# A three-layer interaction network on one core: field-and-band order of the layer-0 pairs, and running block totals of the direct parts

**Profile.** One profiled execution on the slowest core, in us unless ns is written; L12 is line 12 of the kernel. 1 busy time (PEld: TensorE's weight loads), 2 busy tenths in 40 slices (PEclk: granted clock), 3 DMA queues, 4 the chain that ended last, 5 costly groups with the idle time before them and its releaser, 6 DMA issues.

```text
span 2586.9 us, 32534 instructions
## 1 busy us (share of the span) xinstructions
PE 2476.9 (96%) x8896; PEld 1597.8 (62%) x8896; DVE 2244.9 (87%) x2042; ACT 1293.9 (50%) x1504; POOL 2130.7 (82%) x1303
## 2 busy tenths in 40 slices
PE   0599999999999999999999999999999999999998
PEld 0366666666666666666666666666666666666665
DVE  1599989899888989989899888989989899888986
ACT  1255545445455555545545455545545545455543
POOL 6698888888887888889888888988889888886654
PEclk9999999999999999999999999999999999999999
DMA  4757657566666647657566666647656666666631
GB/s 90 174 197 223 185 161 218 150 203 212 160 194 206 187 157 221 191 156 214 153 205 207 171 188 205 197 144 220 202 150 209 164 201 200 186 179 199 213 126 72
DMA packets 122575, 471.44 MB, mean 182 GB/s; under 512 B 26091, under 2 KB 58030, under 8 KB 82291
## 3 DMA queue, kind: packets, MB, share of 16 engines
q1 hardware_dynamic: 93520, 461.35, 58.6%
q0 software_dynamic: 19968, 5.15, 2.3%
q10 hardware_dynamic: 9059, 4.60, 0.7%
HBM read 463.34 MB, written 7.61 MB: 182 GB/s over the span
## 4 chain that ended last, share of the span: by engine, by line
PE 81%; DMA 10%; DVE 2%; POOL 2%; issue 2%; SPq 2%; ACT 1%; DVEq 0%; POOLq 0%; ACTq 0%
PE z_bank L864 31%; PE z_bank L840 15%; PE z_bank L877 15%; PE z_bank L879 14%; DMA x_bcast<-x0t_scratch 8%; PE xk L832 3%; PE side L896 2%; POOL gathered_x L434 2%; DMA x_stack<-x0t_scratch 1%; PE side L904 1%; DVE split_products L728 1%; DVE products L728 1%; ACT product_hi L574 1%; DMA x0t_scratch<-hid 0%; ACT direct L593 0%
## 5 line engine op out<-in xcount | busy, mean ns | idle before, releaser
L442 POOL TENSOR_TENSOR product_lo<-products,product_hi 128x1024 fp32r<-128x1024 f32 (+1 forms) x640 | 1522.6, 2397 | 288.0 <-ACT product_hi L574 276.4
L728 DVE TENSOR_TENSOR products<-xk,x_bcast 128x1024 f32<-128x1024 f32 x1024 | 1210.8, 1211 | 97.2 <-DMA x_bcast<-x0t_scratch 54.1
L574 ACT CAST product_hi<-products 128x1024 fp32r<-128x1024 f32 (+1 forms) x640 | 672.0, 1050 | 868.9 <-DVE products L728 839.5
L864 PE MATMUL z_bank<-products,w_whole 128*128 128x512 f32 (+2 forms) x2176 | 1026.0, 594 | 3.9 <-DVE products L728 3.7
L877 PE MATMUL z_bank<-product_hi,w_hi 128*128 128x512 f32 (+1 forms) x1920 | 853.9, 454 | 31.4 <-ACT product_hi L574 31.1
L840 PE MATMUL z_bank<-product_lo,w_hi 128*128 128x512 f32 (+1 forms) x1920 | 727.8, 460 | 2.2 <-POOL product_lo L442 2.2
L434 POOL DMA_INDIRECT gathered_x<-in_tbl,ids_now x624 | 601.9, 965 | 143.6 <-issue 129.3
L879 PE MATMUL z_bank<-product_hi,w_lo 128*128 128x512 f32 (+1 forms) x1792 | 704.7, 393 | 0.0
L864 PEld LDWEIGHTS z_bank<-products,w_whole 128*128 128x128 f32 (+2 forms) x2176 | 405.8, 189 | 313.8 <-issue 265.6
L840 PEld LDWEIGHTS z_bank<-product_lo,w_hi 128*128 128x128 f32 (+1 forms) x1920 | 355.6, 189 | 227.7 <-issue 129.5
L877 PEld LDWEIGHTS z_bank<-product_hi,w_hi 128*128 128x128 f32 (+1 forms) x1920 | 361.9, 189 | 189.3 <-issue 79.9
(11 more groups left out here) (34 smaller groups left out, 536.8 us busy)
## 6 DMA issues: line engine op xcount, KB each, us to landing
x_bcast<-x0t_scratch SPq DMA_DIRECT2D x256, 1024.0 KB, 9.6
x_pair<-x0t_scratch SPq DMA_DIRECT2D x128, 546.0 KB
x_bcast<-x0t_scratch SPq DMA_DIRECT2D x64, 768.0 KB
x_pair<-x0t_scratch SPq DMA_DIRECT2D x64, 468.0 KB
x_bcast<-x0t_scratch SPq DMA_DIRECT2D x64, 256.0 KB
x_stack<-x0t_scratch SPq DMA_DIRECT2D x192, 78.0 KB
gathered_x<-in_tbl,ids_now POOLq DMA_INDIRECT x624, 7.9
x0t_scratch<-x0t SPq DMA_DIRECT2D x16, 256.0 KB
```

The costliest lines, as they stand in the source:

```text
L442: nc.gpsimd.tensor_tensor(product_lo[0:r, at, 0:group.n, :], product_of(i, group, group.c, group.n), product_hi[0:r, at, 0:group.n, :].bit ...
L574: nc.scalar.copy(product_hi[0:r, at, 0:group.n, :], product_of(i, group, group.c, group.n))\
L728: last = nc.vector.tensor_tensor(product_of(i, group, c, n), a.unsqueeze(1).broadcast_to([r, n, COLS]), b, ALU.mult)
L864: last = nc.tensor.matmul(z_now, w_whole[0:r, place[which, c], :], product_of(i, group, c, 1)[:, 0, :], start=(c == 0), stop=(ends and lat ...
```

**Timings so far.**

| what | before |
|---|---|
| time, median of 3 runs (lowest to highest) | 2586.16 us (2585.62 to 2587.59) |
| the profiled execution's own time | 2588.73 us |
| its span in the trace | 2586.9 us |
| TensorE busy | 2476.9 us, 96% |
| VectorE busy | 2244.9 us, 87% |
| GpSimd busy | 2130.7 us, 82% |
| ScalarE busy | 1293.9 us, 50% |
| DMA queue of the loads, share of 16 engines | 58.6%, 461.35 MB |
| chain that ended last | TensorE 81%, DMA 10%, VectorE 2% |
| first pairs: first issue, first product of layer 0 | 67.8 us, 83.0 us |

**Reference program.**

```python
x0 = xk = inputs                      # [2048, 39, 16]
for idx, (W, b) in enumerate(params): # 128 outputs each
    z = relu(einsum('bhd,bkd,hks->bsd', x0, xk, W) + b[None, :, None])
    if idx != n_layers - 1:
        xk = z[:, :64, :]
        direct.append(z[:, 64:, :])
    else:
        direct.append(z)
logit = sum(concatenate(direct, axis=1), axis=-1)
h = concatenate([logit, dense_ctx], axis=1)
h = maximum(h @ W_top1 + b_top1, 0.0)
h = maximum(h @ W_top2 + b_top2, 0.0)
y = h @ W_top3
```

**Patch.** The layer-0 pairs of field f and band r, which were on partition 39r + f, are put on partition 3f + r. The three transfers of `x0_pair` for a tile become one with 117 partitions of 7 chunks (the third band had 6), and the three of `x0_stack` become one; the scratch has one repeated field more, and the layer-0 weights are laid out to fit, with zeros for the spare chunk of the third band. The direct parts, each of which VectorE reduced over its four dimensions into a slot of its own (128x128), are added into running totals of 128x512 for the block; the totals are reduced over the dimensions when the logits are formed. The first tile's layer-2 part is written into its total by ScalarE, and the first two tiles' parts of layers 0 and 1 are added in one step, so that a block has three adds of either kind instead of four reduces.

```diff
-BAND_CHUNKS = (PAIR_CHUNKS, PAIR_CHUNKS, DELTAS - 2 * PAIR_CHUNKS)
-LAST_PAIR_ROWS = (DELTAS - BANDS * (PAIR_CHUNKS - 1)) * FIELDS
-WRAPPED = DELTAS - 1 + FIELDS
+SPARE_BAND = BANDS - 1
+WRAPPED = BANDS * PAIR_CHUNKS - 1 + FIELDS
...
+SUMS_2 = TILES - 1
...
-    if layer == 0:
-        return LAST_PAIR_ROWS if c == PAIR_CHUNKS - 1 else PAIR_ROWS
-    return P
+    return PAIR_ROWS if layer == 0 else P
...
-        tile_sums_10 = sb("tile_sums_10", [P, TILES, P])
-        tile_sums_2 = sb("tile_sums_2", [P, TILES, P])
+        block_sum_10 = sb("block_sum_10", [P, COLS])
+        block_sum_2 = sb("block_sum_2", [P, COLS])
...
             def load_pair(i, q):
-                for r in range(BANDS):
-                    run = BAND_CHUNKS[r] * COLS
-                    band = x0_pair[r * FIELDS:(r + 1) * FIELDS, 0:BAND_CHUNKS[r], :].rearrange("p c n -> p (c n)")
-                    sp.dma_start(band, source(i, r * PAIR_CHUNKS, q, [[COLS, FIELDS], [1, run]]))\
-                        .then_inc(pair_loaded, 16)
-                    sp.dma_start(x0_stack[r * FIELDS:(r + 1) * FIELDS, :],
-                                 source(i, 0, q, [[COLS, FIELDS], [1, COLS]])).then_inc(pair_loaded, 16)
+
+                bands = [[COLS, FIELDS], [PAIR_CHUNKS * COLS, BANDS], [1, PAIR_CHUNKS * COLS]]
+                sp.dma_start(x0_pair[:, :, :].rearrange("p c n -> p (c n)"), source(i, 0, q, bands))\
+                    .then_inc(pair_loaded, 16)
+                sp.dma_start(x0_stack[:, :], source(i, 0, q, [[COLS, FIELDS], [0, BANDS], [1, COLS]]))\
+                    .then_inc(pair_loaded, 16)
...
-                part = slice(r * FIELDS, (r + 1) * FIELDS)
+                first = r * PAIR_CHUNKS
+                chunks = min(PAIR_CHUNKS, DELTAS - first)
+                part = slice(r, PAIR_ROWS, BANDS)
...
+            for w in (w0_sum, w0_swapped):
+                act.dma_start(w[SPARE_BAND:PAIR_ROWS:BANDS, PAIR_CHUNKS - 1, :], t["w0_none"])\
+                    .then_inc(cin_w_loaded, 16)
...
-            def direct_all(tile, q, contracted):
+            def direct_all(i, q, contracted):
                 act.wait_ge(product_used, contracted)
-                if not (isinstance(tile, int) and tile == 0):
-                    act.wait_ge(summed_2, tile)
-                nc.scalar.activation(direct_2[:, :], z_of(q)[:, :], ACT.Relu, bias=bias[2][:])\
+                if q == 0:
+                    if not is_first(i):
+                        act.wait_ge(logits_ready, i)
+                elif not (is_first(i) and q == 1):
+                    act.wait_ge(summed_2, SUMS_2 * i + (q - 1))
+                to = block_sum_2 if q == 0 else direct_2
+                nc.scalar.activation(to[:, :], z_of(q)[:, :], ACT.Relu, bias=bias[2][:])\
                     .then_inc(z_evac[2], 1)
...
-                nc.vector.tensor_reduce(tile_sums_10[:, q, :],
-                                        direct_10[:, q % 2, :].rearrange("p (d b) -> p b d", b=P),
-                                        AX.X, ALU.add).then_inc(summed_10, 1)
+                before = direct_10[:, 0, :] if q == 1 else block_sum_10[:, :]
+                nc.vector.tensor_add(block_sum_10[:, :], before, direct_10[:, q % 2, :])\
+                    .then_inc(summed_10, 2 if q == 1 else 1)
...
-                nc.vector.tensor_reduce(tile_sums_2[:, q, :], direct_2[:, :].rearrange("p (d b) -> p b d", b=P),
-                                        AX.X, ALU.add).then_inc(summed_2, 1)
+                nc.vector.tensor_add(block_sum_2[:, :], block_sum_2[:, :], direct_2[:, :]).then_inc(summed_2, 1)
...
-                for out, sums in ((logit_10, tile_sums_10), (logit_2, tile_sums_2)):
-                    last = nc.vector.tensor_reduce(out[:], sums[:, :, :].rearrange("p q b -> p b q"), AX.X, ALU.add)
+                for out, sums in ((logit_10, block_sum_10), (logit_2, block_sum_2)):
+                    last = nc.vector.tensor_reduce(out[:], sums[:, :].rearrange("p (d b) -> p b d", b=P), AX.X, ALU.add)
...
-                    if q > 0:
+                    if q > 1:
                         sum_2(i, q - 1)
-                    elif not first:
+                    elif q == 0 and not first:
                         sum_2(i - 1, TILES - 1)
                         logits(i - 1)
+                    if q == 1 and not first:
                         dve.wait_ge(logits_ready, i)
-                    sum_10(i, q)
+                    if q > 0:
+                        sum_10(i, q)
```

More of the change, by code:

```diff
@@ L494, in _ @@
             for r in range(BANDS):
-                chunks, first = BAND_CHUNKS[r], r * PAIR_CHUNKS
-                part = slice(r * FIELDS, (r + 1) * FIELDS)
+                first = r * PAIR_CHUNKS
+                chunks = min(PAIR_CHUNKS, DELTAS - first)
+                part = slice(r, PAIR_ROWS, BANDS)
                 act.dma_start(w0_sum[part, 0:chunks, :],
@@ L529, in _ @@
             act.wait_ge(w0_summed, 1)
-            act.dma_start(w0_sum[0:FIELDS, 0, :],
+            act.dma_start(w0_sum[0:PAIR_ROWS:BANDS, 0, :],
                           bass.AP(t["w0_h_wrapped"].tensor, 0, [[(FIELDS + 1) * SIZE, FIELDS], [1, SIZE]]))\
@@ L562, in stack @@
             def stack(tile):
-                act.wait_ge(pair_loaded, 16 * 2 * BANDS * (tile + 1))
+                act.wait_ge(pair_loaded, 16 * 2 * (tile + 1))
                 nc.scalar.copy(x0_stack_now[:, :], x0_stack[:]).then_inc(stack_ready, 1)
@@ L647, in before_first @@
                         if not (first and q == 0):
-                            direct_all(tile - 1, q - 1, number(i, first_layer[0]))
+                            direct_all(i if q > 0 else i - 1, (q - 1) % TILES, number(i, first_layer[0]))
                         if q == 1 and not first:
@@ L683, in _ @@
             work(BLOCKS - 1, last=True)
-            direct_all(TILES * BLOCKS - 1, TILES - 1, number(BLOCKS - 1, LAST[-1][-1]) + 1)
+            direct_all(BLOCKS - 1, TILES - 1, number(BLOCKS - 1, LAST[-1][-1]) + 1)
             evac_h1(BLOCKS - 1, BLOCKS)
@@ L691, in _ @@
         def _(dve):
[L692 to L697, removed]
+            dve.wait_ge(cin_w_loaded, 16 * (2 * BANDS + 2 + 2 * (2 * PIECES + 1)))
+            nc.vector.tensor_add(w0_sum, w0_sum, w0_swapped).then_inc(w0_summed, 1)
             dve.wait_ge(w0_diag_loaded, 16)
@@ L759, in sum_10 @@
                 dve.wait_ge(z_evac[1], TILES * i + q + 1)
-                nc.vector.tensor_reduce(tile_sums_10[:, q, :],
-                                        direct_10[:, q % 2, :].rearrange("p (d b) -> p b d", b=P),
-                                        AX.X, ALU.add).then_inc(summed_10, 1)
+                before = direct_10[:, 0, :] if q == 1 else block_sum_10[:, :]
+                nc.vector.tensor_add(block_sum_10[:, :], before, direct_10[:, q % 2, :])\
+                    .then_inc(summed_10, 2 if q == 1 else 1)
             def sum_2(i, q):
                 dve.wait_ge(z_evac[2], TILES * i + q + 1)
-                nc.vector.tensor_reduce(tile_sums_2[:, q, :], direct_2[:, :].rearrange("p (d b) -> p b d", b=P),
-                                        AX.X, ALU.add).then_inc(summed_2, 1)
+                nc.vector.tensor_add(block_sum_2[:, :], block_sum_2[:, :], direct_2[:, :]).then_inc(summed_2, 1)
             def logits(i):
                 dve.wait_ge(summed_10, TILES * (i + 1))
-                dve.wait_ge(summed_2, TILES * (i + 1))
+                dve.wait_ge(summed_2, SUMS_2 * (i + 1))
                 if not is_first(i):
                     dve.wait_ge(h1_ready, i)
-                for out, sums in ((logit_10, tile_sums_10), (logit_2, tile_sums_2)):
-                    last = nc.vector.tensor_reduce(out[:], sums[:, :, :].rearrange("p q b -> p b q"), AX.X, ALU.add)
+                for out, sums in ((logit_10, block_sum_10), (logit_2, block_sum_2)):
+                    last = nc.vector.tensor_reduce(out[:], sums[:, :].rearrange("p (d b) -> p b d", b=P), AX.X, ALU.add)
                 last.then_inc(logits_ready, 1)
-            dve.wait_ge(pair_loaded, 16 * 2 * BANDS)
+            dve.wait_ge(pair_loaded, 16 * 2)
             dve.wait_ge(stack_ready, 1)
@@ L789, in work @@
                     if next_zeroth:
-                        dve.wait_ge(pair_loaded, 16 * 2 * BANDS * (tile + 2))
+                        dve.wait_ge(pair_loaded, 16 * 2 * (tile + 2))
                         dve.wait_ge(stack_ready, tile + 2)
                         make(i, next_zeroth)
-                    if q > 0:
+                    if q > 1:
                         sum_2(i, q - 1)
-                    elif not first:
+                    elif q == 0 and not first:
                         sum_2(i - 1, TILES - 1)
                         logits(i - 1)
+                    if q == 1 and not first:
                         dve.wait_ge(logits_ready, i)
-                    sum_10(i, q)
+                    if q > 0:
+                        sum_10(i, q)
```

(1 more changed line is left out.)

**Effect.** Change in run time: -0.46%.

| | before | after |
|---|---|---|
| time, median of 9 runs (lowest to highest) | 2586.4 us (2584.53 to 2587.59) | 2575.12 us (2567.59 to 2584.91) |
| ratio, 95% interval | | 0.9954 [0.9945, 0.9964] |
| the profiled execution's own time, span | 2588.73, 2586.9 us | 2570.21, 2568.2 us |

The change is 0.46% faster, and its runs lie further apart. The page after: busy time, the queue of the loads and an instruction queue.

What follows compares the result with a forecast made beforehand. The prediction took TensorE to bound the kernel and summed gains of 5 (first load), 2 (second load), 6.5 (blocks) and 0.4 us (last sum), about 14 us, to 2572 us, between 2552 and 2585.

Steps and rivals of the forecast that it cites:

- a TensorE that misses 0.78 us per block has at most 12.5 us to give: In the 16 blocks: TensorE is busy but for 0.78 us each, so faster feeding can recover at most 12.5 us.
- the blocks give back 6 to 7 us: In each block: pair load landing earlier and VectorE with more slack recover about half of 12.5 us, 6 to 7 us.
- the start gives 7 us: Before the first logits: first pair load 5 us shorter, about 2 us of it issue; second load's TensorE idling 2 us less.
- one transfer over 117 partitions moves faster: Pair loads: one transfer over 117 partitions instead of 39 should move faster despite carrying 5% more; part of the start's 5 us.
- the sums take 70 us from VectorE, off the path: Direct-part sums: VectorE loses 4.5 us of work per block, about 70 us in all; only 0.4 us at the end counts.
- The way to the slower side: In each block: slower large transfer delays the broadcast behind it, costing TensorE 1.5 us, 24 us in all, 2610 us; slower: 0.11.

**Why the prediction was right in the total and wrong in its parts.**

The prediction, 2572 us after a sum of gains of 14 us, held the measured 2575.12 us, but that was luck: the sum came out right through two errors that nearly cancel. (Below, the memsets are small VectorE instructions ahead of all its other work, whose result is overwritten later. The first and the last logits are those of the first and the last of the 16 blocks of samples; they are formed when the block's sums are done.)

**The main cause of the measured outcome.** The two transfers per tile gain some 44 us, and the shorter code of VectorE takes 31 to 34 us of them back. The change made the code ahead of VectorE's block loop 4 instructions shorter. From there on VectorE stood twice at each of 13 jumps back, for 1.2 to 2.8 us ahead of the first product of the new turn and for 3.2 to 3.8 us ahead of the second, while an instruction queue moved 65 packets more. With 4 memsets ahead of the loop, which put it back to where it stood, the changed kernel took 2544.4 us, and with 16 of them 2541.42 us, 0.9825 [0.9811, 0.9838] of before; the waits and the packets were gone. The kernel before with 252 memsets, its loop 256 instructions behind the place in the change, got the waits at the same two products and took 2659.07 us, 73.5 us more. This matches what the Trainium skill says in "Runtime: NRT & Kernel Launch", section "Instruction fetch mechanics": instruction memory is refilled in blocks of 256 instructions, and a jump back to code that is no longer in the window of two blocks has to wait for a fetch. The runs agree with it: a loop of 266 or 267 instructions was fetched anew or not according to where it began. It waited where it began at VectorE's 186th instruction (the change) or at the 442nd (252 memsets), and in both cases its queue ran just 4 instructions between the two waits; it did not wait where it began at the 190th (the kernel before, and the change with 4 memsets) or the 202nd (16 memsets). Borders of blocks behind the 189th and the 445th instruction fit all of these: from the 186th the loop would touch three blocks, from the 190th or the 202nd two. The borders are worked out from these counts and were not seen themselves.

**Step "a TensorE that misses 0.78 us per block has at most 12.5 us to give".** This step failed. The prediction read the modelled busy time of TensorE as full work. The 15 blocks from the first logits to the last took 2305.5 us before and 2274.6 us with the changed transfers and sums and 16 memsets, 30.9 us less for the same matmuls; TensorE's busy time in them fell with it, from 2290.1 to 2269.0 us (in the whole execution from 2476.9 to 2452.4 us). So 21 us of the 30.9 had stood inside "busy", which is a modelled figure, and only some 10 us as idle time; how the profile spreads the 21 us over the matmuls was not followed.

**Step "the blocks give back 6 to 7 us".** The mechanism was right and the outcome was not. VectorE's wait for broadcasts fell from 54.1 to 4.6 us in the change, and to 14.4 us with 16 memsets, where no fetch holds VectorE up; this is as argued, that the pair load delays them less. But the repeated fetch put a new wait in the place of the old: the blocks of the change were only 1.1 us faster in the profiled executions, where 30.9 us were to be had. The prediction looked at no effect of the number of instructions.

**Step "the start gives 7 us".** Mis-sized: the first logits came 16.7 us earlier. The first pair load is 3.7 us shorter from its first issue to the first product (67.8 to 83.0 us before, 61.27 to 72.83 us after), against 5 expected; the issue of two transfers instead of six saved about 0.5 us of it (1.9 us for 2.4), not the 2 us counted. For the second load ScalarE waited 1.43 us instead of 7.53 us, and the way from the first product to the first logits is 6.5 us shorter, against 2 expected. The remaining 6.5 us lie ahead of the loads, mostly with one gather of GpSimd that took 6.10 us in the profile before and about 1 us after. One of 5.81 us came back in the run with 32 of the adds moved behind others, which has the new transfers, so those few microseconds are not shown to belong to the change.

**Step "one transfer over 117 partitions moves faster".** Right: the loads took 58.6% of the engines' time in 2586.9 us and 48.4% in 2568.2 us, for 1% more bytes. With the new transfers alone, without the running totals, and 16 memsets the kernel took 2543.81 us, as fast as with both parts to within 0.1%. The Trainium skill, "SBUF — State Buffer", section "Door 1: The DMA port swizzle", has the rate depend on how many ports the partitions reach, and by its table partitions 0 to 38 reach half of them and 117 all 16. The trace agrees in direction, and no run here separates the number of ports from the number of transfers.

**Step "the sums take 70 us from VectorE, off the path".** Off the path is right: with the running totals alone, the old transfers and 16 memsets the kernel took 2592.51 us, 1.0022 [1.0013, 1.0031] of before, a little slower. The size is wrong: VectorE's busy time fell by 11.6 us in the change. An add of 128x512 took 0.69 us, as estimated, only where GpSimd was not subtracting; 48 of them took 1.82 us on average, and one that began 0.1 us ahead of a subtraction of 2.37 us took 3.03 us. The Trainium skill, "SBUF — State Buffer", section "Who interferes with whom", says that a VectorE instruction with two SBUF inputs contends with a GpSimd instruction that reads SBUF, while a tensor_reduce does not. The trace agrees, as the reduces of the kernel before stayed at 1.02 to 1.08 us. So do VectorE's products, whose first input lies in PSUM: in the change 392 of the 1024 whole products of layers 1 and 2 (128x1024) began and ended within a subtraction of GpSimd, and none of the 1024 took more than 1.23 us. Moving 32 adds out of the way took 54.3 us from VectorE's busy time and nothing from the time of the blocks (2276.7 us for the 15 blocks, 2274.6 without the move).

**The way to the slower side.** That one large transfer is slower and delays the broadcasts did not happen: the wait for broadcasts nearly vanished.

**What stays open.** Why the runs of the change lie within 17 us of each other, while those with 16 memsets lie within 3 us, was not tested; that a repeated fetch varies from run to run is only a guess. Nor was it isolated why the same two waits per jump cost 31 to 34 us in the change and 73.5 us in the kernel before. The wait of up to 2.8 us ahead of the first product behind a jump, which the profile puts down to a TensorE instruction, belongs to the fetch: with 16 memsets the waits put down to that instruction fell from 22.2 to 1.6 us, and with 252 in the kernel before the wait ahead of the same product stands there as one without a releaser.

**What to carry to other kernels.**

After any change to a loop, look at the packets of the instruction queues and at waits without a releaser at the loop's head: code that moves by four instructions can cost most of what the change gains, and a few idle instructions ahead of the loop can settle it: 4 or 16 did here, while 252 ahead of another kernel's loop brought the waits about. A wait that the profile puts down to an engine can be such a fetch as well. Do not take a modelled busy time of 99% as a bound on what faster feeding may bring: the same 8896 matmuls were busy for 24.5 us less when their operands came sooner. An add of VectorE with both inputs in SBUF is priced by what GpSimd does at the time, not by its size alone.

**What the runs showed of the hardware that was not expected.**

- A loop of VectorE of 266 or 267 instructions ran without a wait, or with two waits behind each jump back, by the place of its code alone: 1.2 to 2.8 and 3.2 to 3.8 us in the change, 3.3 to 3.8 and 3.6 to 3.9 us in the kernel before with 252 memsets. In both, 4 instructions ran between the two waits and five packets of 8 KB a turn passed on an instruction queue; the price was 31 to 34 us in the change and 73.5 us in the kernel before.
- An add of 128x512 with both inputs in SBUF took 0.68 to 3.06 us; the long ones ended some 0.55 us after GpSimd's subtraction.
- Six transfers of 39 partitions per tile took more of the engines' time than two of 117 with more bytes: 58.6% against 48.4%.
